# Layer zero's ordering, basis and weights set beside its first gathers, the reload set inside the second sorting pass, and GpSimd's drain left out at block ends

### Which function is being tuned?

```python
edge_index = jnp.stack([src, dst])
h = jnp.maximum(_layernorm(x), 0.0)
x = x + _L0_gnn_ref(h, edge_index, edge_attr_2, L0_weight)   # messages go to src
h = jnp.maximum(_layernorm(x), 0.0)
x = x + _L1_gnn_ref(h, edge_index, ...)                      # edge and node perceptrons
h = jnp.maximum(_layernorm(x), 0.0)
x = x + _L2_gnn_ref(h, edge_index, edge_type_8, ...)         # eight relations, two rounds
h = jnp.maximum(_layernorm(x), 0.0)
x = x + _L3_gnn_ref(h, edge_weight, src, dst)                # four rounds of y[row] += w * y[col]

def _L0_gnn_ref(x, edge_index, edge_attr, weight):
    row, col = (edge_index[0], edge_index[1])
    x_j = x[col]
    bx, by = linear_basis(edge_attr[:, 0], 4), linear_basis(edge_attr[:, 1], 4)
    t = (bx[:, :, None] * by[:, None, :]).reshape(-1, 16)
    msg = sum over k of t[:, k, None] * (x_j @ w_flat[k])
    return jax.ops.segment_sum(msg, row, num_segments=100000)
```

### What does the change do?

GpSimd's drain is left out at the end of every block. The reload and the three operations behind it move into the high pass's block, and the norm's eight pieces run one in each turn and the last behind the seventh. `order_a`, the weights, the basis and then the messages share layer zero's block; `order_a` writes the gather indices first, and GpSimd waits for those alone; PE waits for the weights. `order_b` comes behind the messages and the carry in the same block. The basis keeps its scratch tiles in the message tile, and the records lie in the basis tile.

```diff
     def block(self):
-        return self.ctx.enter_context(self.nc.Block())
+        return self.ctx.enter_context(self.nc.Block(no_gpsimd_drain=True))
...
         def _(dve):
+            if reload is not None:
+                dve.wait_ge(loaded, 16)
+                nc.vector.tensor_copy(ki[:], rec[:, :, 0]).then_inc(read, 1)
...
+                nc.vector.tensor_scalar(minus_digit[:], ki[:], -1.0, None, ALU.mult).then_inc(read, 1)
...
-            if norm:
-                for step in norm.dve(dve, 0):
-                    step()
...
-                steps = dict(zip(DVE_AT, norm.dve(dve, t + 1))) if norm else {}
+                steps = dict(zip(DVE_AT, norm.dve(dve, t))) if norm else {}
...
             turns(dve, rank_columns)
+            if norm:
+                for step in norm.dve(dve, TURNS):
+                    step()
...
-    reload_phase(nc, s, "reload_" + n, rec, halfway)
-    sort_pass(nc, s, "high_" + n, rec, s["minus_hi"], s["base_hi"], HI, out, False, normed=normed)
+    sort_pass(nc, s, "high_" + n, rec, s["minus_hi"], s["base_hi"], HI, out, False, normed=normed, reload=halfway)
...
+def order_part(st, block, nc, s, name, table, o, payload, room, free=None):
...
+        if free is not None:
+            free(sp)
+        sp.dma_start(rec, rows).then_inc(landed, 16)
...
+        dve.wait_ge(landed, 16)
+        nc.vector.tensor_copy(o["gather"][:, 0:COLS], rec[:, :, 1]).then_inc(gathered, 1)
...
     @block.gpsimd
     def _(pool):
+        if ready is not None:
+            pool.wait_ge(ready, 1)
+            pool.sem_inc(tick, 1)
         for n, t, g in groups:
...
-        order_phase(nc, s, "order_a", sorted_src, by_src, [(weight[:], 2), (attr[:], (3, 5))])
-        order_phase(nc, s, "order_b", sorted_dst, by_dst, [(kind[:], 2)])
...
-            basis_phase(nc, s, attr, basis, msgs[:, :, F])
...
             with Phase(nc, "layer0") as st:
...
+                gathered = order_part(st, block, nc, s, "order_a", sorted_src, by_src, [(weight[:], 2), (attr[:], (3, 5))], room)
+                loaded = pad_part(st, block, nc, "pad0", [wpad[:]],
...
+                basis_part(st, block, nc, s, attr, basis, msgs[:, :, F], split_in(0), split_in(2 * BASIS))
...
+                    pe.wait_ge(*loaded)
...
                 made = carry_part(st, block, nc, s, "carry0", by_src, scans, carry[:, 0:F], bank)
+                order_part(st, block, nc, s, "order_b", sorted_dst, by_dst, [(kind[:], 2)], room, lambda sp: scans.done(sp, TURNS))
                 taken = fold_part(st, block, nc, s, d, w, banks, scans)
```

More of the change, by code:

```diff
@@ L569, in zero_tables, with sort_pass @@
     sp.wait_ge(s["x_in"], 32)
-def sort_pass(nc, s, name, rec, minus_digit, base, buckets, out, first, aside=None, normed=None):
+def sort_pass(nc, s, name, rec, minus_digit, base, buckets, out, first, aside=None, normed=None, reload=None):
     NO, SHARE, NJ = 8, 4, 4
@@ L600, in sort_pass @@
         ring = s["ring"]
+        ki, loaded, read = ph.sb("ki", [P, COLS], i32), ph.sem("loaded"), ph.sem("read")
         LAG = 3
@@ L617, in _ @@
         def _(dve):
+            if reload is not None:
+                dve.wait_ge(loaded, 16)
+                nc.vector.tensor_copy(ki[:], rec[:, :, 0]).then_inc(read, 1)
+                dve.wait_ge(read, 1)
+                nc.vector.tensor_scalar(ki[:], ki[:], LO_BITS, None, ALU.logical_shift_right).then_inc(read, 1)
+                dve.wait_ge(read, 2)
+                nc.vector.tensor_scalar(minus_digit[:], ki[:], -1.0, None, ALU.mult).then_inc(read, 1)
+                dve.wait_ge(read, 3)
             nc.vector.tensor_scalar(digit[:], minus_digit[:].rearrange("p (n f) -> p n f", f=SHARE)[:, :, SHARE - 1], -1.0, None,
@@ L706, in _ @@
             mine = [k for k in range(BODY) if k % SHARE < SHARE - 1]
-            if norm:
-                for step in norm.act(act, 0):
-                    step()
+            if reload is not None:
+                act.wait_ge(read, 3)
             def columns(t, first_turn):
-                steps = dict(zip(ACT_AT, norm.act(act, t + 1))) if norm else {}
+                steps = dict(zip(ACT_AT, norm.act(act, t))) if norm else {}
                 def distance(n):
@@ L744, in _ @@
             turns(act, columns)
+            if norm:
+                for step in norm.act(act, TURNS):
+                    step()
+        if reload is not None:
+            @block.sync
+            def _(sp):
+                sp.dma_start(rec[:], reload.rearrange("(p j) w -> p j w", j=COLS)).then_inc(loaded, 16)
         if aside is not None:
@@ L775, in sort_pass @@
     s["ring"].end_phase(range(RING), 16 * GROUP * TURNS)
[L778 to L798, removed]
 def enter_phase(nc):
@@ new lines, in sort_records, with __init__ @@
+    sort_pass(nc, s, "high_" + n, rec, s["minus_hi"], s["base_hi"], HI, out, False, normed=normed, reload=halfway)
+class OrderRoom:
+    def __init__(self, st, rec, flag_ps):
+        self.rec, self.flag_ps = rec, flag_ps
+        self.before, self.after = st.sb("before", [P, REC]), st.sb("after", [P, REC])
+        self.open = st.sb("open", [P, COLS])
+        self.length, self.no_end, self.row0 = st.sb("length", [P, 1]), st.sb("no_end", [P, 1]), st.sb("row0", [P, 1])
+        self.spare_i, self.spare = st.sb("spare_i", [P, COLS], i32), st.sb("spare", [P, COLS])
+        self.flag = st.sb("flag", [P, 2, F2])
+        self.numbered = st.sem("numbered")
@@ new lines, in number_part, with _ @@
+def number_part(block, nc, room):
+    @block.gpsimd
+    def _(pool):
+        nc.gpsimd.iota(room.spare_i[:], pattern=[[1, COLS]], base=NODES + SPARE, channel_multiplier=COLS).then_inc(room.numbered, 1)
+def order_part(st, block, nc, s, name, table, o, payload, room, free=None):
+    ph = Part(st, name)
+    rec, before, after, open_, spare, flag, flag_ps = room.rec, room.before, room.after, room.open, room.spare, room.flag, room.flag_ps
+    length, no_end, row0 = room.length, room.no_end, room.row0
+    key = o["key"]
+    cleared, landed, edges, gathered, own, flags, turned = (
+        ph.sem(n) for n in ("cleared", "landed", "edges", "gathered", "own", "flags", "turned"))
+    rows = table.rearrange("(p j) w -> p j w", j=COLS)
+    @block.sync
+    def _(sp):
+        if free is not None:
+            free(sp)
+        sp.dma_start(rec, rows).then_inc(landed, 16)
+        sp.wait_ge(cleared, 2)
+        by_part(sp, before[1:P, :], rows[0:P - 1, COLS - 1, :], edges)
+        by_part(sp, after[0:P - 1, :], rows[1:P, 0, :], edges)
+    @block.vector
+    def _(dve):
+        nc.vector.memset(before[:], -1.0).then_inc(cleared, 1)
+        nc.vector.memset(after[:], -1.0).then_inc(cleared, 1)
+        c = Chain(dve, own)
+        dve.wait_ge(landed, 16)
+        nc.vector.tensor_copy(o["gather"][:, 0:COLS], rec[:, :, 1]).then_inc(gathered, 1)
+        c.do(nc.vector.tensor_copy(key[:], rec[:, :, 0]))
+        c.do(nc.vector.memset(o["same"][:, 0:1], 0.0))
+        c.do(nc.vector.tensor_copy(o["other"][:], rec[:, :, 1]))
+        for tile, field in payload:
+            c.do(nc.vector.tensor_copy(tile, rec[:, :, field] if isinstance(field, int) else rec[:, :, field[0]:field[1]]))
+        dve.wait_ge(room.numbered, 1)
+        c.do(nc.vector.tensor_copy(spare[:], room.spare_i[:]))
+        dve.wait_ge(edges, 64)
+        c.sync()
+        c.do(nc.vector.tensor_tensor(o["same"][:, 1:COLS], key[:, 1:COLS], key[:, 0:COLS - 1], ALU.is_equal))
+        c.do(nc.vector.tensor_tensor(open_[:, 0:COLS - 1], key[:, 0:COLS - 1], key[:, 1:COLS], ALU.is_equal))
+        c.do(nc.vector.tensor_tensor(open_[:, COLS - 1:COLS], key[:, COLS - 1:COLS], after[:, 0:1], ALU.is_equal))
+        c.do(nc.vector.tensor_scalar(o["first"][:], key[:], key[:, 0:1], None, ALU.is_equal))
+        c.do(nc.vector.tensor_tensor(o["goes_on"][:], key[:, 0:1], before[:, 0:1], ALU.is_equal))
+        c.sync()
+        c.do(nc.vector.tensor_tensor(spare[:], spare[:], key[:], ALU.subtract))
+        c.sync()
+        c.do(nc.vector.tensor_tensor(spare[:], spare[:], open_[:], ALU.mult))
+        c.sync()
+        c.do(nc.vector.tensor_tensor(o["write"][:], spare[:], key[:], ALU.add))
+        c.do(nc.vector.tensor_reduce(length[:], o["first"][:], AX, ALU.add))
+        c.do(nc.vector.tensor_tensor(no_end[:], o["first"][:, COLS - 1:COLS], open_[:, COLS - 1:COLS], ALU.mult))
+        c.do(nc.vector.tensor_copy(row0[:], room.spare_i[:, 0:1]))
+        c.sync()
+        c.do(nc.vector.tensor_copy(o["write_i"][:], o["write"][:]))
+        c.do(nc.vector.scalar_tensor_tensor(out=o["end_key"][:], in0=no_end[:], scalar=float(FAR), in1=key[:, 0:1],
+                                            op0=ALU.mult, op1=ALU.add))
+        c.do(nc.vector.scalar_tensor_tensor(out=length[:], in0=no_end[:], scalar=float(FAR), in1=length[:],
+                                            op0=ALU.mult, op1=ALU.add))
+        c.do(nc.vector.tensor_scalar(row0[:], row0[:], float(-NODES - SPARE), None, ALU.add))
+        c.sync()
```

(98 more changed lines are left out.)

### What does the profiler show before the change?

How to read it: one execution, slowest core, us unless ns; L and a number is a source line. 1 busy time by engine, 2 the same in 40 slices (tenths; PEclk the granted TensorE clock), 3 DMA queues, 4 the chain that set the end, 5 groups by cost and what they waited for, 6 DMA issues and landing times. The chain is left out here.

```text
span 10534.9 us, 53042 instructions
## 1 busy us (share of the span) xinstructions
PE 3781.5 (36%) x13686; PEld 1905.4 (18%) x13749; DVE 3423.9 (33%) x7716; ACT 1678.5 (16%) x3136; POOL 5922.9 (56%) x5957
## 2 busy tenths in 40 slices
PE   3433314311987966566783452310220000000000
PEld 1001113200433432222332332310110000000000
DVE  6665536413632333233332773311430000000000
ACT  4654400000532311111121000000210000000000
POOL 3556656774034035556435555676457676767775
PEclk8665557655988988778897666655665555555555
DMA  5000010001211000000000111110421111111101
GB/s 162 3 12 12 12 24 6 6 7 28 76 30 23 16 18 11 16 14 15 14 11 6 13 16 16 12 17 23 121 62 12 13 11 11 13 11 6 6 6 53
DMA packets 293604, 248.45 MB, mean 24 GB/s; under 512 B 175689, under 2 KB 261101, under 8 KB 288911
## 3 DMA queue, kind: packets, MB, share of 16 engines
q0 software_dynamic: 191360, 69.08, 6.9%
q1 hardware_dynamic: 101622, 175.30, 5.7%
q10 hardware_dynamic: 316, 0.60, 0.0%
HBM read 125.17 MB, written 119.33 MB: 23 GB/s over the span
## 5 line engine op out<-in xcount | busy, mean ns | idle before, releaser
L2565 POOL DMA_INDIRECT prop_rows<-step,places x1176 | 1192.6, 1014 | 382.4 <-issue 375.1
L1289 PE MATMUL steps_bank<-ident,msgs 128*16 128x128 f32 x4 | 1.5, 381 | 2201.6 <-remote 1652.5
L1704 PE MATMUL nmlp_mid_ps<-nmlp_hid,w_self 128*128 128x500 f32 x1600 | 742.5, 608 | 76.8 <-DVE nmlp_mid L1820 71.6
L1966 POOL DMA_INDIRECT t_mlp<-emlp_res_rows,tile_write x392 | 406.7, 1037 | 580.0 <-DVE emlp_res_rows L2157 463.7
L768 POOL DMA_INDIRECT sorted_once<-low_a_data,low_a_place x392 | 382.5, 976 | 353.4 <-DVE low_a_place L681 235.4
L1618 POOL DMA_INDIRECT edge_rows<-t_h,tile_src x392 | 377.8, 964 | 357.1 <-DVE emlp_stack L1473 240.7
L2023 PE MATMUL emlp_mid_ps<-emlp_hid,w_self 128*128 128x512 f32 x784 | 428.7, 675 | 308.4 <-DVE emlp_mid L2146 188.5
L2586 DVE TENSOR_TENSOR msgs<-prop_rows,weight 128x128 f32<-128x128 f32 x196 | 57.2, 292 | 1472.4 <-DMA prop_rows<-step,places 1019.4
L768 POOL DMA_INDIRECT sorted_src<-high_a_data,high_a_place x392 | 390.7, 997 | 238.1 <-issue 116.7
L1030 POOL DMA_INDIRECT layer_rows<-t_mlp,b_gather x392 | 376.8, 961 | 260.8 <-issue 128.8
L1842 POOL DMA_DIRECT2D t_mlp<-nmlp_res_rows x25 | 13.9, 554 | 881.5 <-DVE nmlp_res_rows L1802 881.5
(11 more groups left out here) (428 smaller groups left out, 9571.7 us busy)
## 6 DMA issues: line engine op xcount, KB each, us to landing
prop_rows<-step,places POOLq DMA_INDIRECT x1176
t_agg<-zero SPq DMA_DIRECT2D x12, 1400.0 KB
nrel_sums<-t_agg SPq DMA_DIRECT2D x25, 672.0 KB
emlp_same<-same_flat SPq DMA_DIRECT2D x14, 896.0 KB
t_h<-nmlp_norm_h SPq DMA_DIRECT2D x16, 700.0 KB
nmlp_rows<-t_h SPq DMA_DIRECT2D x25, 448.0 KB
step<-msgs SPq DMA_DIRECT2D x18, 448.0 KB
t_mlp<-nmlp_res_rows POOLq DMA_DIRECT2D x25, 265.6 KB
```

The lines of the kernel that those rows point to most:

```text
L1704: last = nc.tensor.matmul(mid_ps[:, h, 0:M], w["self"][:, j, h * P:(h + 1) * P], hid[:, u % 2, j, :], start=(j == 0), stop=(j == 1))
L1966: pool.indirect_dma_start(out=out, out_offset=bass.IndirectOffsetOnAxis(ap=tiles[2][:, c * CHUNK + k:c * CHUNK + k + 1], axis=0), in_=res_ ...
L2565: pool.indirect_dma_start(out=rows[:, g, k * width:(k + 1) * width], out_offset=None, in_=table, in_offset=bass.IndirectOffsetOnAxis(ap=ga ...
```

### What were the times without the change?

| what | value |
|---|---|
| time, median of 3 (lowest to highest) | 10501.89 us (10499.83 to 10515.88) |
| the profiled execution: its time, its span | 10536.62 us, 10534.9 us |
| busy share of the span | POOL 56%, PE 36%, DVE 33%, PE weight load 18%, ACT 16% |
| low pass: last scatter issued; reload: DMA issued, minus_hi begun | 740.91; 752.07, 759.73 |
| high pass: first norm step begun, its last ended | 761.04, 772.51 |
| high pass: first scatter issued | 782.2 |
| order_a: load issued; gather indices made | 1381.96; 1392.97 |
| order_b: load issued; last operation begun | 1400.20; 1415.27 |
| basis: ACT begun, product begun; weights: DMA begun | 1417.16, 1426.30; 1435.76 |
| layer zero: last gather, first scatter issued | 2000.98, 2002.28 |
| message reductions on DVE from 1500, 1600, 1900, 2000, 2100 on, 100 us each | 23, 34, 36, 8, 9 |
| DVE: folded weights taken; tile order's DMAs issued from | 2469.48; 2516.16 |

### What was expected?

GpSimd's indirect DMAs were taken to set the order, but VectorE the end of layer zero's block. The terms 39 + 10 + 52 - 30 = 71 us off 10502 gave about 10430 us, range 10385 to 10475.

### What happened to the run time?

The kernel now needs 0.57% less time.

| | before | changed |
|---|---|---|
| time, median of 7 and 7 | 10501.89 us (10485.13 to 10522.63) | 10449.44 us (10378.31 to 10477.35) |
| the profiled execution: its time, its span | 10536.62 us, 10534.9 us | 10445.23 us, 10443.5 us |
| first scatter of the high pass | 782.2 | 772.7 |
| high pass: first to last scatter issued | 587.5 us | 595.8 us |
| high pass's last scatter to first gather, issued | 72.3 us | 18.3 us |

The ratio is 0.9943, with a 95% interval of 0.9915 to 0.9970: 60 us less by the ratio, 52.5 by the medians. The two profiled executions differ by 91 us. They are one execution each, and that of before lies 35 us over its median, so places can be read from them, and the size only from the medians.

A forecast was written before the change was run, and what follows sets the result against it.

The forecast's parts named there:

- The earlier gathers: Layer zero's start: GpSimd waits only for the load and one cast, so the first gather comes 52 us earlier, if messages follow.
- starving of the basis: Layer zero's block: the basis gets its code slowly beside the gathers; with the whole tail lost as well, 10475 us.
- The drains: Block ends: four GpSimd drains stand alone between its last work and the barrier; removing them saves 39 us in all.
- The norm in the high pass: High pass: the first norm piece no longer precedes the first place, and its successor hides under the scatters; 10 us.
- The tail: End of layer zero's block: order_b in VectorE's slow stretch takes 30 to 50 us, losing 30 of the 52 us.
- The range's low end: Whole kernel: 10385 us if the tail in layer zero costs nothing.
- the time might end slower: Layer zero: VectorE and PE lack code, messages some 80 us late, order_b adds 60 us; 10510 to 10520 us; slower 0.03.

### Why was the prediction about right, and which of its terms were not?

The main cause: GpSimd now starts layer zero's 392 gathers 18.3 us after the sort's last scatter instead of 72.3, because order_a's tail, order_b, basis and weights no longer stand before them. With this part alone the kernel took 0.9953 of the time before (0.9938 to 0.9968), 49 us less, where the whole change measured 0.9943 (0.9915 to 0.9970) and, a second time, 0.9936 (0.9914 to 0.9958): 60 and 66 us by the ratios.

**The earlier gathers, forecast at 52 us: right.** In the whole change the gap fell by 54.1 us, 2.8 of them the drain's; with layer zero's part alone by 51.1. The first gather did wait only for the load and one cast (cast at 1385.43, gather at 1386.81). The feared starving of the basis did not come: the first product stood at 1414.18, while gathers ran. Gathers and scatters themselves took 6.6 and 7.4 us longer in that execution, 3.4 and 0.4 in the other.

**The drains, forecast at 39 us: too many by 18.** The forecast took four of GpSimd's drains, each alone at a block end, as removed. Two of the four were; the other two (high pass, last layer), with two more that had run unseen beside other engines' work (layers zero and two), moved into the small block that clears semaphores, where they take 6.0, 8.6, 8.6 and 14.5 us. And a fifth that stood alone, 7.8 us behind the node perceptrons, was not in the forecast; it did go, for 7.6 us. Between layer zero and the next stage, where 14.2 us of drain had run under VectorE's tail for nothing, 8.6 now stand on the path. With the drain left out alone, the ways over the seven block ends, from the last work to the first behind it, came out 21.0 us shorter in all, and the time 0.998 (0.9957 to 1.0002), 21 us. The function that opens its block without the edited method, and its line in the trace of before, could have told this ahead of time. Taking the small block's drain out too gave 19.2 us more at the block ends.

**The norm in the high pass, forecast at 10 us: half of it.** From the low pass's last scatter to the high pass's first it took 41.3 us before, 33.1 with the drain alone left out and 22.9 in the changed kernel, so 10 are this step's. But the pass from first to last scatter was 586 to 588 us in four traces of the old order and 586 to 596, mean 592, in five of the new. About 5 us went back; why was not tried.

**The tail (VectorE's work behind the messages, with order_b now in it), forecast to eat 30 of the 52 us: the mechanism was there, the size was not.** order_b took 42 us on VectorE behind the messages (forecast 30 to 50; in front it cost 16). But layer zero's part alone, forecast at 52 - 30 = 22 us, measured 49 (33 to 64). Whether the 42 us land on the path depends on how far the messages have got when the scatters begin. Holding the scatters back showed why: 28 reductions took 52 us with GpSimd waiting and 282 beside its scatters. Four traces have layer zero's block as the change makes it. In three of them 27 or 28 reductions were left, and VectorE was done 2.5 to 8.9 us before GpSimd: the tail ate nothing, and even the 47 us that VectorE had stood behind GpSimd in the kernel before were gone. In the fourth, a second execution of the changed kernel, 31 were left, as in all three traces with the old layer zero, and took 361 us; VectorE ended 67 us behind GpSimd. There GpSimd was done 59.5 us earlier than in before and VectorE 37.0, so the tail ate 22.5, and the moved drain 8.2 more. Why 28 are left in one execution and 31 in another, no trace says.

So the forecast of 71 us, for 52.5 measured by the medians and 60 by the ratio, was near partly by luck. Drains and norm were put 23 us too high, and layer zero's part, with its tail, 27 us too low. The parts as measured, 49 + 21 + 5, add up to 75, within the interval of both measurements of the whole (32 to 89 and 44 to 89 us). The range's low end was also mis-added: with nothing lost at the tail the forecast's terms give 101 us and 10401, not 10385. The forecast that the time might end slower, with messages 80 us late, did not come near: they began 42 us earlier.

What stays open: putting order_b back in front, which cost 16 us there, gave 0.9918 (0.9903 to 0.9933), although VectorE then still ended the block 22 us behind GpSimd. Against the kernel with only the drain left out, measured beside it, its trace is 56 us ahead at the node perceptrons' first load and 95 at the end; the other 39 lie in later stages, whose code is the same in both, and no trace says why. Such differences are large: from the first gather of the edge perceptrons, issued while the nodes' stage runs, to their last scatter it took 2648.7 and 2508.2 us in two profiled executions of the same unchanged kernel; no part of the change but the drain's acts on that stretch. The times spread as well: 83 us over 9 executions of the changed kernel, 118 us over 22 of the kernel before beside it.

### What carries over to other kernels?

When a wait is taken out in one helper, look for every other place that makes the same wait: here a block opened by hand kept its drain, and stood 8.6 us on the path where the removed one had run for nothing under another engine's tail. List every place where the wait stands, too: one of 7.8 us was left out of the forecast. When an engine with nothing but indirect DMAs to issue is the bottleneck, give it its indices first and set all else beside it, but count what other engines have left when its next unbroken run begins: a step left then took 10 us here instead of 1.9.

### What did the runs show of the hardware?

VectorE and PE slowed down while GpSimd issued indirect DMAs without a break. A message reduction with its product came every 10 to 11.6 us beside the scatters, every 2.8 us beside gathers that wait now and then, and every 1.9 us with GpSimd waiting, while DMA engines were 5 to 8% busy beside scatters and gathers. The waits show as "issue" or "remote", so that the instructions arrive late is the likely reading; only that GpSimd's run is the cause was shown. PE's granted clock followed: 0.96 of full speed, near its upper level of 2.4 GHz, in the 50 us with GpSimd waiting, and 0.57, near the lower of 1.2 GHz, beside the scatters, where PE stood idle for some 40 us between groups.

The Trainium skill ("Perfetto Trace Analysis", section "DMA Instruction — SWDGE (GPSIMD)") says that such an instruction's recorded end is when the last descriptor is written, not when data have landed. This case agrees: the last store of layer zero's block is recorded until 2491.3 us, GpSimd's wait for its landing ended at 2492.8, and the barrier behind it came at 2493.1.

A drain of GpSimd right behind its DMAs took 6.0 to 14.6 us, in whichever block it stood, and a second one behind it, in the kernel before, 0.03 to 0.05. Not all of that is on the path even where it stands alone: leaving out one of 8.6 us behind layer zero gave 0.8, since SyncE's own work in the same block stood beside it.
